# A re-ordered opening in a CIN recommendation kernel: layer-0 inputs built on the chip, weights of layers 1 and 2 moved to other queues and other moments

**Profiler page.** The page is one execution under the profiler, slowest core; times in us unless marked ns, Lnnn a source line. Parts: engine busy times, 40 slices in busy tenths (PEclk is TensorE's granted clock), DMA queues, the critical chain, the costliest instruction groups (busy, mean ns, idle before and its releaser), DMA issues.

```text
span 2813.8 us, 66205 instructions
## 1 busy us (share of the span) xinstructions
PE 2652.6 (94%) x17912; PEld 2642.9 (94%) x17912; DVE 2269.9 (81%) x4563; ACT 1825.8 (65%) x4774; POOL 2256.7 (80%) x1921
## 2 busy tenths in 40 slices
PE   0279999999999999999999999999999999999998
PEld 0179999999999999999999999999999999999987
DVE  1278888888888888888887888888888888888873
ACT  0266767667666666666666767676766666666653
POOL 5388888888888888888888888888888888877753
PEclk9989999999999999999999999999999999999998
DMA  9734464444545464544554455545554546454531
GB/s 178 171 81 129 122 162 122 125 125 123 160 112 138 113 170 115 137 115 132 152 132 116 119 150 135 133 119 134 150 134 116 136 119 163 114 135 113 136 106 28
DMA packets 204534, 363.66 MB, mean 129 GB/s; under 512 B 66097, under 2 KB 118988, under 8 KB 204236
## 3 DMA queue, kind: packets, MB, share of 16 engines
q1 hardware_dynamic: 174080, 344.02, 44.7%
q0 software_dynamic: 10656, 2.92, 3.3%
q10 hardware_dynamic: 19628, 15.27, 2.0%
HBM read 357.87 MB, written 26.75 MB: 137 GB/s over the span
## 4 chain that ended last, share of the span: by engine, by line
PE 92%; ACTq 2%; POOL 1%; issue 1%; DMA 1%; SPq 1%; DVE 1%; ACT 0%; POOLq 0%; DVEq 0%
PE acc L564 60%; PE acc L565 28%; PE acc L586 2%; PE hrep L597 1%; ACTq L703 1%; DMA lin<-w 1%; POOL raw L441 1%; ACTq L682 0%; POOL xlo_p L487 0%; POOL prod_p L481 0%; DMA xs<-xt 0%; PE hrep L653 0%; SPq L295 0%; PE acc L632 0%; PE acc L631 0%
## 5 line engine op out<-in xcount | busy, mean ns | idle before, releaser
L564 PE MATMUL acc<-W,xhi_d 128*128 128x400 f32 x5632 | 1733.8, 367 | 15.7 <-DVE xlo_d L943 15.6
L565 PE MATMUL acc<-W,xlo_d 128*128 128x200 f32 x5632 | 1435.9, 255 | 0.0
L943 DVE TENSOR_TENSOR xlo_d<-prod_d,xhi_d 128x512 fp32r<-128x512 f32 (+1 forms) x1536 | 983.1, 640 | 220.2 <-ACT xhi_d L741 215.3
L935 DVE TENSOR_TENSOR prod_d<-hrep,xrep 128x512 f32<-128x512 f32 (+1 forms) x1536 | 1039.0, 677 | 100.5 <-ACT hrep L777 34.9
L487 POOL TENSOR_TENSOR xlo_p<-prod_p,xhi_p 128x512 fp32r<-128x512 f32 (+1 forms) x768 | 959.2, 1249 | 176.8 <-ACT xhi_p L735 128.4
L565 PEld LDWEIGHTS acc<-W,xlo_d 128*128 128x128 f32 x5632 | 1079.6, 192 | 0.0
L564 PEld LDWEIGHTS acc<-W,xhi_d 128*128 128x128 f32 x5632 | 1061.1, 188 | 17.4 <-DVE xlo_d L943 17.1
L564 PE MATMUL acc<-W,xhi_p 128*128 128x400 f32 x2944 | 917.8, 363 | 133.7 <-POOL xlo_p L487 133.7
L741 ACT ACTIVATE xhi_d<-prod_d 128x512 fp32r<-128x512 f32 (+1 forms) x1536 | 887.0, 578 | 236.4 <-PE acc L565 220.6
L481 POOL TENSOR_TENSOR prod_p<-hrep_s,xrep 128x512 f32<-128x512 f32 x512 | 667.4, 1304 | 163.7 <-ACT hrep_s L772 113.4
L565 PE MATMUL acc<-W,xlo_p 128*128 128x200 f32 x2944 | 751.8, 255 | 0.0
(11 more groups left out here) (79 smaller groups left out, 913.8 us busy)
## 6 DMA issues: line engine op xcount, KB each, us to landing
xrep<-xs SPq DMA_DIRECT2D x384, 384.0 KB, 4.3
l0x<-xs SPq DMA_DIRECT2D x384, 136.5 KB
xrep<-xs SPq DMA_DIRECT2D x384, 128.0 KB, 4.7
xrep<-xs SPq DMA_DIRECT2D x128, 336.0 KB, 5.1
xrep<-xe SPq DMA_DIRECT2D x128, 96.0 KB, 5.5
xe<-xs SPq DMA_DIRECT2D x40, 256.0 KB, 3.6
l0x<-xs SPq DMA_DIRECT2D x384, 19.5 KB
lin<-w ACTq DMA_DIRECT2D x8, 750.0 KB, 7.8
```

Source lines behind the costliest of these rows:

```text
L564: pe.matmul(bank[:, 0:2 * OUTS], hi, w, start=first, stop=last, skip_group_check=True)
L565: return pe.matmul(bank[:, 0:OUTS], lo, w[:, 0:OUTS], start=False, stop=last, skip_group_check=True)
L935: nc.vector.tensor_tensor(to, h, xrep[:, (par + layer - 1) % 2, a:a + count, :], ALU.mult).then_inc(s_prod_d, 1)
L943: op = nc.vector.tensor_tensor(xlo_d[:, slot, 0:split], bank[:, 0:split], xhi_d[:, slot, 0:split].bitcast(F32), ALU.subtract)
```

**Timings so far.**

| what | value |
|---|---|
| time, median of 3 | 2806.42 us (2805.46 to 2812.66) |
| profiled execution, its own time | 2815.94 us |
| its span | 2813.8 us |
| PE busy in the span | 2652.6 us (94%) |
| chain that ended last | PE 92%, ScalarE's queue 2%, GpSimd 1%, DMA 1% |
| PE busy in the 40 slices | 0279999999999999999999999999999999999998 |

**Task.**

```python
inputs = emb[feature_ids] * feature_vals[:, :, None]
h = inputs
for i in range(3):
    x = jnp.einsum('bhd,bmd->bhmd', h, inputs).reshape(B, -1, 16)
    x = jax.nn.relu(jnp.einsum('bcd,oc->bod', x, Ws[i]) + bs[i][None, :, None])
    if i != 2:
        h, direct = (x[:, :100], x[:, 100:])
    else:
        direct = x
    finals.append(direct)
cin_result = jnp.sum(jnp.concatenate(finals, axis=1), axis=-1)
d = jax.nn.relu(inputs.reshape(B, -1) @ dnn_W0.T + dnn_b0)
d = jax.nn.relu(d @ dnn_W1.T + dnn_b1)
out = (jnp.concatenate((cin_result, d), axis=1) @ fc_W.T + fc_b)[:, 0]
out = out + jnp.sum(bias_emb[feature_ids][..., 0] * feature_vals, axis=1)
```

**Change tried.** The first two chunks' layer-0 inputs are no longer loaded from DRAM: VectorE scales the first tile (`first_scale`), lays out the pairs (`lay_out_pairs`), TensorE transposes them (`first_inputs`), and VectorE copies them to `l0x` (`first_layer0`). The first tile is turned and stored in two parts, four chunks and twelve. `xe` is gone; its block of `xrep` is loaded from `xs` by three DMAs, in every step. W1's relayout and load are issued by SyncE's queue from the start. ScalarE issues W2's relayout when W1's relayout has landed and ahead of W1's split. W1 is split ahead of the first products. W2's load is issued by SyncE behind the blocks of chunks 0 and 1, and W2 is split in four pieces inside step 1. Step 0 does all of layer 0 ahead of layer 1. In the loop, scaling, turning and storing the next tile come a step later, with the gathers spread otherwise.

```diff
 def step_order(i):
-    return [g for g in ORDER if layer_of(*g) in present(i)]
+
+    order = [g for g in ORDER if layer_of(*g) in present(i)]
+    if isinstance(i, int) and i == 0:
+        order.sort(key=lambda g: layer_of(*g))
+    return order
...
-        PIECES = [[(0, KT[0])]] + 2 * [[(0, 8), (8, 16), (16, ODD), (ODD, KT[1])]]
+        BLOCK_SEM = [32, 32, 32, 64]
+        PIECES = [[(0, KT[0])]] + 2 * [[(8, 16), (0, 8), (16, ODD), (ODD, KT[1])]]
...
-        W_DMAS = [7, 17, 17]
+        W_DMAS = [7, 13, 13]
...
+        W2_AT = {3: 0, 4: 1, 5: 2, 6: 3}
+        W2_NEEDED = {("D", 6): 6, ("P", 4): 7, ("D", 8): 8, ("D", 11): 9}
...
+        def pairs(c):
+
+            return xrep[:, 1, :, :].rearrange("p t n -> p (t n)")[
+                :, c * L0_SLOTS * L0_ROWS:(c + 1) * L0_SLOTS * L0_ROWS].rearrange("p (s r) -> p s r", r=L0_ROWS)
...
+        def rows_of_weights(engine, layer, src):
...
+        def load_weights(engine, layer, src):
+            engine.wait_ge(s_lin[layer], 16 * LIN_DMAS[layer])
...
+            engine.dma_start(to[0:H_MAIN, :, :], rows[0:H_MAIN, 0:ODD, :]).then_inc(s, 16)
...
+            engine.dma_start(rest[H_MAIN:P - 4, 0, :],
+                             rows[H_MAIN:HID, QUARTER:FIELDS, :].rearrange("i j o -> j i o")).then_inc(s, 16)
...
+            engine.dma_start(rest[:, 2, :],
+                             rows[0:64, LAST_T, :].unsqueeze(0).broadcast_to([2, 64, OUTS])).then_inc(s, 16)
...
-            sp.dma_start(idi[:], ids.rearrange("(p t) m -> p (t m)", p=P)).then_inc(s_small, 16)
+            sp.dma_start(idi[:], ids.rearrange("(p t) m -> p (t m)", p=P)).then_inc(s_ids_in, 16)
             sp.dma_start(val[:], vals.rearrange("(p t) m -> p (t m)", p=P)).then_inc(s_small, 16)
+            rows_of_weights(sp, 1, w1)
             sp.dma_start(fcw[:], fc_w.partition_broadcast(P)).then_inc(s_fc, 16)
             sp.dma_start(fcb[:], fc_b.partition_broadcast(P)).then_inc(s_fc, 16)
             sp.wait_ge(s_pad, 1)
-            sp.dma_start(xe[:, QUARTER - 4:QUARTER, 4, :],
-                         prod_p[:, 2, :].rearrange("p (r n) -> p r n", n=P)).then_inc(s_one, 16)
...
+            load_weights(sp, 1, w1)
...
                                  field_rows(c, M_MAIN, BLOCK_M).partition_broadcast(QUARTER)).then_inc(
...
                 else:
-                    sp.dma_start(xrep[H_MAIN:P, buf, SPARE:SPARE + 6, :],
-                                 xe[bass.ds(c, 1), :, :, :].squeeze(0)).then_inc(s_xblk[e], 16)
+                    x = field_rows(c, 0, M_ALL)
+                    sp.dma_start(xrep[H_MAIN:P, buf, SPARE:SPARE + 4, :].rearrange("p t n -> p (t n)"),
+                                 bass.AP(tensor=x.tensor, offset=x.offset,
+                                         ap=[[4 * P, 8], [0, 4], [1, 4 * P]])).then_inc(s_xblk[e], 16)
+                    x = field_rows(c, QUARTER, M_ALL - QUARTER)
+                    sp.dma_start(xrep[H_MAIN:P - 4, buf, SPARE + 4, :],
+                                 bass.AP(tensor=x.tensor, offset=x.offset,
+                                         ap=[[P, 7], [0, 4], [1, P]])).then_inc(s_xblk[e], 16)
+                    sp.dma_start(xrep[H_MAIN:P, buf, SPARE + 5, :],
+                                 field_rows(c, LAST_T, 1).partition_broadcast(QUARTER)).then_inc(s_xblk[e], 16)
...
-            store_inputs(0)
-            sp.wait_ge(s_xs, 128)
-            load_layer0(0)
+            sp.wait_ge(s_xt0, 1)
+            store_rows(0, 0, EARLY, s_x0)
+            sp.wait_ge(s_x0, 128)
             sp.wait_ge(s_wlo, W_DONE[0])
-            for e in (1, 2, 0):
+            for e in (1, 2, 0, 3):
                 load_block(0, 0, e)
-            spread_inputs(0)
-            sp.wait_ge(s_prod_p, p_num(-1, 1) + 1)
-            load_layer0(1)
-            sp.wait_ge(s_one, 16)
-            sp.wait_ge(s_xe, 16 * XE_DMAS)
-            load_block(0, 0, 3)
-            for e in (1, 2, 0, 3):
-                sp.wait_ge(s_xblk[e], 32)
-                load_block(1, 1, e)
+            sp.wait_ge(s_pt, 4)
             sp.wait_ge(s_prod_p, p_num(0, 1) + 1)
             load_layer0(2)
+            for e in (1, 2, 0, 3):
+                sp.wait_ge(s_xblk[e], BLOCK_SEM[e])
+                load_block(1, 1, e)
+            load_weights(sp, 2, w2)
+            sp.wait_ge(s_xt, 1)
+            store_rows(0, EARLY, DIM - EARLY, s_xs)
+            store_dense_inputs(0)
             step(1, 0)
...
+                    if isinstance(i, int) and i < 1:
+                        pool.wait_ge(s_l0c, (i + 2) * 2)
+                    else:
+                        pool.wait_ge(s_l0x, i * 96)
...
             pool.wait_ge(s_ids, 4)
-            copy_idx(0, 1)
             for m in range(FIELDS):
                 gather(m)
-            pool.wait_ge(s_pad, 1)
-            scale(0, False)
-            copy_idx(1, 2)
+            pool.wait_ge(s_ids, 8)
+            pool.wait_ge(s_gather, 16 * FIELDS)
+            copy_idx(1, 1)
+            pool.wait_ge(s_xin, 3)
+            gather(0)
             product(-1, 1, 0)
             step(-1, 1, 0)
-            pool.wait_ge(s_one, 16)
-            early = [m for m in range(FIELDS) if m * (DIM - 1) // FIELDS < DIM - 1 - FREE_AT]
-            step(0, 0, 0, early[0:12])
-            step(1, 1, 0, early[12:])
+            step(0, 0, 0, range(1, 10))
+            step(1, 1, 0, range(10, BEFORE))
...
-                if first and isinstance(i, int) and c == 0:
+                if first and layer < 2 and isinstance(i, int) and c == 0:
                     pe.wait_ge(s_wlo, W_DONE[layer])
+                if layer == 2 and isinstance(i, int) and i == 1 and (kind, g) in W2_NEEDED:
+                    pe.wait_ge(s_wlo, W2_NEEDED[(kind, g)])
...
+            def first_inputs(c, banks):
+
+                pe.wait_ge(s_pairs, 2 * c + 2)
+                for n in range(L0_SLOTS):
+                    t = pe.transpose(banks[n // 4][0:L0_ROWS, n % 4 * P:(n % 4 + 1) * P], pairs(c)[:, n, :], ident[:])
+                    if n % 4 == 3:
+                        t.then_inc(s_pt, 1)
+
             pe.wait_ge(s_ident, 2)
             pe.wait_ge(s_pad, 1)
+            first_inputs(0, (prod_d[0], prod_d[1]))
+            first_inputs(1, (prod_d[2], acc[2]))
             step(-1)
             step(0)
             step(1)
...
+            def split_weights(layer, n):
+                a, b = PIECES[layer][n]
...
                     act.wait_ge(s_w[layer], 16 * W_DMAS[layer])
-                for a, b in PIECES[layer]:
-                    nc.scalar.activation(weights(layer)[:, a:b, 0, :], raw_weights(layer, a, b),
-                                         ACT.Copy).then_inc(s_whi, 1)
+                nc.scalar.activation(weights(layer)[:, a:b, 0, :], raw_weights(layer, a, b), ACT.Copy).then_inc(s_whi, 1)
...
+                    elif layers == (0,):
+                        high(i + 1, kind, 0)
+                    if isinstance(i, int) and i == 1 and kind == "D" and g in W2_AT:
+                        split_weights(2, W2_AT[g])
...
-            rows_of_weights(1, w1)
             load_layer0_weights()
-            load_weights(1, w1)
-            rows_of_weights(2, w2)
-            split_weights(0)
-            load_weights(2, w2)
+            split_weights(0, 0)
+            act.wait_ge(s_lin[1], 16 * LIN_DMAS[1])
+            rows_of_weights(act, 2, w2)
+            for n in range(len(PIECES[1])):
+                split_weights(1, n)
             high(-1, "P", 0)
             step(-1)
-            split_weights(1)
-            high(0, "P", 0)
             step(0)
-            split_weights(2)
             step(1)
...
+            dve.wait_ge(s_ids_in, 16)
+            table_rows(slice(0, FIELDS), idx[:], 0)
+            table_rows(slice(0, TILES * FIELDS), idi[:], 4)
...
+            nc.vector.memset(xin[:, :, M_ALL:XT_COLS], 0.0).then_inc(s_pad, 1)
+
+            def first_scale():
+
+                dve.wait_ge(s_small, 16)
+                dve.wait_ge(s_gather, 16 * FIELDS)
+                rows = raw[:].rearrange("p (m d) -> p d m", d=EMB_COLS)
+                v, more = val[:, 0:FIELDS], M_ALL - FIELDS
+                nc.vector.tensor_tensor(xin[:, :, 0:FIELDS], rows[:, 0:DIM, :],
+                                        v.unsqueeze(1).broadcast_to([P, DIM, FIELDS]), ALU.mult).then_inc(s_xin, 1)
+                nc.vector.tensor_tensor(xin[:, :, FIELDS:M_ALL], rows[:, 0:DIM, 0:more],
+                                        v[:, 0:more].unsqueeze(1).broadcast_to([P, DIM, more]),
+                                        ALU.mult).then_inc(s_xin, 1)
+                nc.vector.tensor_tensor(fbias[:, 0:FIELDS], rows[:, DIM, :], v, ALU.mult).then_inc(s_xin, 1)
+
+            def turn(a, b, done):
+
+                nc.vector.transpose(xt[:, a:b, :, :].rearrange("p d j s -> p (d j) s"),
+                                    xin[:, a:b, :].rearrange("p d (j s) -> p (d j) s", s=QUARTER)).then_inc(done, 1)
...
+            def lay_out_pairs(c):
```

(168 more changed lines are left out.)

**Outcome.** The edit saved 1.1% of the run time.

| | before | after |
|---|---|---|
| time, median | 2808.92 us (4 runs) | 2777.85 us (4 runs, 2775.03 to 2781.29) |
| ratio to before, 95% interval | | 0.989 (0.9871 to 0.9909), 26 to 36 us faster |
| profiled execution, its time and span | 2815.94, 2813.8 us | 2781.29, 2779.5 us |
| PE busy | 2652.6 us | 2654.9 us |

A forecast was written before the change was run, and what follows sets the result against it. Nothing was taken as TensorE-bound where the change acts: the opening's waits could be won, the loop being full on TensorE. First matmul 18 us plus idle time 20 us gave 2806 - 38 = 2768 us, range 2749 to 2788.

The forecast's parts named there:

- The bound: Opening up to 180 us: 102.0 + 39.4 = 141.4 us without TensorE work can be won; the loop has next to nothing.
- First matmul: Start of TensorE's work: inputs skip the DRAM trip but wait for W1; near 84 us, 18 us earlier than 102.0 us.
- W1's landing: Opening, W1's load sharing the DMA engines with W2's relayout: estimated to have landed at 62 to 70 us.
- Idle time behind it: TensorE's idle time from first matmul to 180 us: of 39.4 us, 19 us expected to stay, 20 us gained.
- the second DRAM tensor: Opening, idle time after the first matmul: the extra block's trip over this tensor goes, 5 us allowed.
- The other side: Loop, full on TensorE: some 126 steps each 0.4 us longer would return 50 us, about 2818 us; slower given 0.03.

**Why the prediction was right, and which term was mis-sized.**

The forecast was 2768 us (2749 to 2788), faster; measured 2777.85 us, 31 us faster than before. The kernel became faster because the opening, in which TensorE waits for inputs and weights, became 28.0 us shorter. That is read from one piece of work that both traces hold, VectorE's 21st sum of an accumulator's two halves in the first loop steps: 261.3 us in place of 289.3 us; "the 21st sum" below is this one. The main cause that a run shows is that the first two chunks' layer-0 inputs are built on the chip: with their trip through DRAM alone put back, 14.3 of these 28.0 us were lost, and 11 us of the time. The other half is not shown piece by piece.

- **The bound.** The forecast took TensorE's waits in the first 180 us as all there is to win. That was right but for 4.3 us in the loop: from 180 to 500 us TensorE is busy without a gap in both.
- **First matmul, 18 us earlier forecast, 10.7 us measured: the mis-sized term.** It was added up from W1's landing (62 to 70 us), its split (7 us) and some 10 us of work on the inputs. W1 landed at 72.9 us and its split took 9.0 us; the last part came out, 9.5 us. The landing had been read from the kernel before, where W2's relayout stood behind W1's load in one queue; in the change it runs beside it from 45.9 us on. With W2's relayout issued behind W1's split, W1 landed at 64.7 us, the first product matmul came at 83.2 us, within 1 us of the 84 us forecast, and the time was 0.985 of before in place of 0.989. So this one piece of the change cost about 8 us in the opening. The Trainium skill says this on its page "DMA: Bandwidth & Descriptors", section "Issuing engines are not separate DMA queues": DMAs of different engines run on the same 16 DMA engines and interleave. This case agrees, by the 8.2 us. The split had been sized by the piece of W2's split that stands on the chain of waits; the whole of it ran from 152.95 to 162.63 us, 9.7 us.
- **Idle time behind it, 20 us forecast as the gain, 19.7 us measured: the sum came true by luck.** Three long waits of TensorE made up 29.9 of the 39.4 us before. Chunk 1's trip through DRAM was 9.9 us, which the forecast did not count; the one behind W1's split was 10.6 us, counted with 7 us; the one behind W2's split was 9.4 us, counted with 10 us. After, 3.3 us of the first two are left, but the third is still there, 11.6 us in five waits up to 148.66 us. With W2's split put back in one piece the 21st sum came 3.6 us later and the time did not change; W2 landed at 128.5 us there and at 129.8 us in the kernel after. For the second DRAM tensor 5 us were counted; no engine waited for it in the first 180 us of the kernel before.
- **Why the trip through DRAM was so long before.** From the turned inputs to the first product it took 23.5 us, with W2's load beside it (the DMA engines were busy for a share of 0.91) and sixteen chunks stored ahead of the first load. With the trip put back in the changed kernel, where W2's load comes later and four chunks are stored first, it took 9.2 us at a share of 0.46; built on the chip, the first product came 4.1 us after scaling. So a good part of what was won at the first product is owed to the later load and the smaller store, which were not told apart; with W2's load alone issued early in the changed kernel, the four chunks' store held the next load for 8.7 us in place of 4.5 us. The price is that the work on the inputs now starts later, behind W1's split: scaling ended at 83.8 us, where the inputs were turned by 74.8 us before.
- **W1's split ahead of the first products** helps the old order a little and hurts the new one. Moved there alone in the kernel before, it gained 6.1 us at the 21st sum and 4.5 us of time. With it put back behind step -1 in the changed kernel, the first product matmul came at 70.9 us in place of 91.3 us, the 21st sum 15.5 us earlier, and the time was 0.982 of before in place of 0.989, some 19 us less. Before, ScalarE split W0 only at 70.7 us, behind its DMA issues, so there was little left to wait for; in the changed kernel that is at 45.9 us, and W1 became the last thing the first products wait for (the gathered rows were there at 61.4 us in the kernel with the split put back).
- **W2's late load** was not what held the end by itself: issued 32 us earlier, into DMA engines that stood idle, it gained 2.1 us at the 21st sum.
- **What these pieces leave.** Put back alone, the building on the chip and the spread split of W2 are worth 14.3 + 3.6 = 17.9 us of the 28.0 us, and two pieces of the change cost 7.9 and 15.5 us. That leaves 10 us, and more if the pieces add up, to what no run put back: the other queue for W1's DMAs, with which W0's split started 24.7 us earlier, the smaller first store, the later load of W2 where the trip is still there, and the dropped second tensor. How they share it stays open.
- **The other side** (a loop slower in every step by two more DMAs and shifted gathers) did not come: the loop between the 21st and the 251st sum took 1549.3 us, 1553.6 us before.

**What to carry to other kernels.**

An opening is one chain; before an early transfer is put beside the one that the chain waits for, read whether the DMA engines are free there: here the early relayout delayed the weights that everything waited for by 8 us, and the engines stood idle right afterwards. A reordered stage changes what each piece is worth, so a piece that gains in the old order (W1's split ahead) is to be tried again in the new one. Compare openings by the same piece of work in both traces, not by busy time.

**What was not expected of the hardware.**

DMA issues that stand behind activations in ScalarE's program did not wait for them to end here: with W2's relayout behind W1's split, the first issue began at 64.69 us, 0.01 us after the first of four activations, and the issues ran beside them to 72.7 us.

GpSimd stood for 5.9 to 7.4 us ahead of one or two of some 330 gathers, waiting for nothing that the profile shows; otherwise 0.30 us lie between gathers that follow each other. The timeline of the kernel before, GpSimd, then TensorE:

```profile
608.50 0.96 POOL L441 DMA_INDIRECT raw<-table,idx  x1 [6.91 <-issue]
...
1542.73 0.94 POOL L441 DMA_INDIRECT raw<-table,idx  x1 [7.03 <-issue]
```

```profile
1546.05 0.70 PE L564 MATMUL acc<-W,xhi_p 128*128 128x400 f32 x1 [2.54 <-POOL xlo_p L487]
```

Each such hold cost TensorE 1.4 to 2.8 us of waiting. Both profiles with the old loop show two of them, all six with the new loop one. Of the 4.3 us gained in the loop, TensorE's idle time is 2.6 us (5.0 us before, 2.4 us after); the other 1.7 us are a longer busy time for the same matmuls, and behind the second hold of the kernel before, from 1546 to 1550 us, the granted clock was 0.60, where it was 1.00 after. Which part of the change removed the hold was not tried.

TensorE's granted clock fell in the opening in every kernel. It was 0.50, the lower of its two levels (1.2 of 2.4 GHz), from 150 to 170 us before, where TensorE was busy for 7.5 of 20 us; it was 0.61, a mean of both levels, from 134 to 150 us after, where it was busy for 9.9 of 16 us. From 180 to 500 us, where it is busy throughout, it was 1.00, the higher level, in both. The first matmuls show that this record is not complete: from 102 to 125 us before it stands at 1.00, but the same 128x400 matmul took 0.58 us at 102.64 us and 0.36 us at 137.17 us.
